# The triangle of attention's decay matrix, moved from the products to the broadcast rows

## The chip, the cores and the metric

One core of a Trainium2 chip runs the whole program in one launch. The metric is the device time of an execution in microseconds (us); the kernel before has a median of 2562.69 us over 3 runs (2562.52 to 2564.77). Work is spread over five engines that run side by side, each through its own list of instructions in order: TensorE (PE, matrix products), VectorE (DVE), ScalarE (ACT), GpSimd (POOL) and SyncE (SP, which issues the DMA transfers). An instruction can wait for a semaphore that another engine or a transfer counts up, and everything behind it on its engine then waits too.

## The reference, cut to what matters

Two layers, each an attention-like block and a feed-forward block. Only the first block is touched. Its heart, for each of 32 heads, over chunks of 128 tokens (in the reference; `dt`, `g` as named there):

```python
G = jnp.cumsum(gc, axis=-1)                      # running sum of the log decay in a chunk
scores = jnp.einsum('bhnid,bhnjd->bhnij', qc, kc)
causal = idx[:, None] >= idx[None, :]
decay = jnp.where(causal, jnp.exp(G[..., :, None] - G[..., None, :]), 0.0)
y_intra = jnp.einsum('bhnij,bhnjd->bhnid', scores * decay, xc)
```

So the decay matrix is the exponential of a difference of two running sums, and it is zero above the diagonal (the triangle). Then a root-mean-square norm, a gate and an output projection follow. There are 4 batches of 256 tokens, that is 2 blocks of 128 tokens in each batch.

## The kernel before, in words

**Rounds and units.** `attention_phase` runs 8 rounds, one for each key/value head `g` (4 query heads share it). A round is a list of 28 units `s`: 2 for k, 2 for v, 8 for q (s = 4 to 11), then 16 of gate and output projection. A unit is 12 products of 128x512 into one of two PSUM banks (L210 to L212, weights split in a high and a low part). From s = 12 on (`r = s - 12`) the core of attention is woven between the units: `PAIR0` says at which `r` each of 12 score blocks is made, `YSLOT` at which `r` each of 8 token blocks `t` gets its product with the values.

**Pairs.** A batch `b` has 2 token blocks and 3 score blocks: `p = 0` (first block with itself), `p = 1` (second block's queries, first block's keys), `p = 2` (second block with itself). With `k = 3 b + p`: PE makes the scores (L655 to L657), ACT the decay from the broadcast rows (`at_ex`, L769, L771, L776), DVE the product of both (`at_m`, L825). For `p = 0` and `p = 2` POOL then zeroes the upper triangle of `at_m` in place (`affine_select`, L890) and counts `at_mask`. PE multiplies with the values `at_xc` (L670, L672), which POOL has made (L898). An even `t` needs `p = 0` alone, an odd `t` needs `p = 1` and `p = 2`.

**The rows.** The running sums lie in DRAM (`sums`). For each round and batch, SP loads two rows, one of each token block, broadcast over all 128 partitions: `GB[b]`, called `at_g_all` in the trace, 2 x 256 KB a batch, 8 transfers a round (L632). Before, all 8 are issued behind the 4 chunks of the gate's weight slab (`in_w_g`) and ahead of the output slab (`in_w_o`), after a wait for the last `at_ex` of the round before. SP runs its rounds in a hardware loop; the other engines' rounds are written out.

**Rotation on POOL.** For the 10 units of k and q, DVE makes two rotated parts (L838 to L840, counted `at_ra`), POOL adds them (L904, counted `at_sum`), ACT copies the sum to the high part (L792), POOL subtracts for the low part (L909, counted `at_rope`). DVE may not start the rotation of number `q` before `at_sum` has `q - 1` and `at_rope` has `q - 2` of them. ACT's list at the units s = 5, 6 has the high part of one q, then a chunk of the gate's slab (`slab_hi`, L184); DVE's list has that chunk's low part (`slab_lo`, L193) ahead of the rotation of its unit. PE may not start unit `s` before `at_ra` of unit `s - 2`, which frees the PSUM bank.

**POOL's list in a round** therefore begins with the rotations of k (s = 0, 1), goes on with those of q (s = 4 to 11), and has the norm (L876, L879, L884), the triangles and the values between r = 0 and r = 12. Behind r = 12 it holds nothing until the next round.

Of the kernel before, what the change touches and what calls it, by code (L numbers as in the profile page):

```python
# [24 lines left out]
ALU = mybir.AluOpType  # L25
# [64 lines left out]
def build(nc, d, out):  # L90
    K = Core()
    with ExitStack() as ctx:
# [63 lines left out]
    + [f"{n}_{v}" for v in "abcd" for n in ("stats", "aggr", "rs", "xn", "xnT", "xh", "xl")]  # L156
    + [f"{n}_{v}" for v in "01" for n in ("dt_ld", "dt_a", "dt_v", "dt_T", "dt_c", "dt_st")]
    + [f"{n}_{v}" for v in "01" for n in ("rt_ld", "rt_a", "rt_v", "rt_T", "rt_x", "rt_g")]
    + ["at_ld", "at_rows", "at_ra", "at_rope", "at_sum", "at_qh", "at_vT", "at_v", "at_vTT", "at_xc", "at_pair", "at_e", "at_m",
       "at_mask", "at_y", "at_th", "at_gate", "at_yg", "at_sq", "at_ss", "at_p", "at_x", "at_rl"]  # L160
    + ["bc_ld", "bc_w", "bc_a", "bc_tap", "bc_cm", "bc_st0", "bc_st1", "bc_st2", "bc_st3"]
    + ["mx_ld", "mx_bc", "mx_row0", "mx_row1", "mx_row2", "mx_row3", "mx_cut", "mx_a", "mx_tap", "mx_th", "mx_cm", "mx_hsT", "mx_pt", "mx_hs",
# [382 lines left out]
def attention_phase(nc, K, d, sums, dtk, upto, left):  # L545
# [24 lines left out]
    with ExitStack() as mem:  # L570
# [45 lines left out]
        @block.sync  # L616
        def _(sp):
            sp.dma_start(cos[:, :], d["cos"]).then_inc(S["at_ld"], 16)
            sp.dma_start(sin[:, :], d["sin"]).then_inc(S["at_ld"], 16)
            sp.dma_start(gnorm[:, :], d["gnorm"]).then_inc(S["at_ld"], 16)  # L620

            def round_(g, last):
                n = N + 4 * g
                for c in range(KC):
                    load_slab(sp, n + 1, 1, g, c)
                for c in range(KC):
                    load_slab(sp, n + 2, 2, g, c)
                sp.wait_ge(S["at_e"], HEAD + PAIRS * g)
                for b in range(NB):
                    for it in range(2):  # L630
                        src = sums[b, it:it + 1, ds(REP0 * P * g, REP0 * P)].broadcast_to([P, REP0 * P])
                        sp.dma_start(GB[b][:, it, :, :].rearrange("p h n -> p (h n)"), src).then_inc(S["at_rows"], 16)  # L632
                for c in range(KC):
                    load_slab(sp, n + 3, 3, g, c)
                for c in range(KC):
                    if last:
                        load_chunk(K, sp, n + 4, c, d["w_r0"][:, c, :], P)
                    else:
                        load_slab(sp, n + 4, 0, g + 1, c)
                if last:  # L640
                    for c in range(KC):
                        load_chunk(K, sp, n + 5, c, d["w_dt1"][:, c, :], P)
            with sp.Fori(0, KV0 - 1) as g:
                round_(g, False)
            round_(KV0 - 1, True)

        @block.tensor
        def _(pe):
# [9 lines left out]

            def product(g, t):
                b = t // 2  # L660
                pe.wait_ge(S["at_mask"], HEAD + NT * g + t + 1)
                if t % 2:
                    pe.wait_ge(S["at_m"], HEAD + PAIRS * g + 3 * b + 2)
                pe.wait_ge(S["at_xc"], HEAD + NT * g + t + 1)
                pe.wait_ge(S["at_sq"], HEAD + NT * g + t)
                pe.wait_ge(S["at_yg"], HEAD + NT * g + t)
                diag = M[(3 * b + (2 if t % 2 else 0)) % 4]
                for h in range(REP0):
                    o = K.PY[:, h * D0:(h + 1) * D0]
                    mm = nc.tensor.matmul(o, diag[:, h, :], XC[t % 4][:, h, :], start=True, stop=(t % 2 == 0))  # L670
                    if t % 2:
                        mm = nc.tensor.matmul(o, M[(3 * b + 1) % 4][:, h, :], XC[(t - 1) % 4][:, h, :], start=False, stop=True)  # L672
                mm.then_inc(S["at_y"], 1)
# [62 lines left out]
        def _(act):  # L736
            act.wait_ge(S["at_ld"], HEAD + 48)

            def round_(g, last):
                n, u, m = N + 4 * g, U + SLOTS * g, T + NT * g  # L740
                for s, (kind, i) in enumerate(units):
                    for j, c in split.get(s, []):
                        hi(act, n, g, j, c, last)
                    if s in (4, 5):
                        act.wait_ge(S["at_vTT"], HEAD + 2 * g + s - 3)
                        act.wait_ge(S["at_xc"], HEAD + NT * g)
                        nc.scalar.activation(V[:, 4 * (s - 4):4 * (s - 4) + 4, :].rearrange("p t n -> p (t n)"), TB[s % 2][:, :],
                                             ACT.Copy).then_inc(S["at_v"], 1)
                    r = s - OFF
                    if r in TURN:  # L750
                        t = TURN.index(r)
                        prev = u + out_slot[t - 2] + 1 if t >= 2 else u - SLOTS + out_slot[t + 6] + 1
                        tile_hi(nc, K, act, m + t, t, prev, TB[t % 2])
                    if r in YSLOT:
                        t = YSLOT.index(r)
                        act.wait_ge(S["at_y"], HEAD + NT * g + t + 1)
                        act.wait_ge(S["at_ss"], HEAD + NT * g + t - 1)
                        nc.scalar.activation(SQ[t % 2][:, :], K.PY[:, :], ACT.Square).then_inc(S["at_sq"], 1)
                    for k in range(PAIRS):
                        if PAIR0[k] == r:  # L760
                            b, p = pairs[k]
                            jt, it = 2 * b + (p == 2), int(p > 0)
                            act.wait_ge(S["at_rows"], HEAD + 128 * (g + 1))
                            act.wait_ge(S["at_m"], HEAD + PAIRS * g + k - 1)
                            alone(act)
                            for h in range(REP0):
                                src, head = GB[b][:, it, h, :], ds(REP0 * g + h, 1)
                                if p == 1:
                                    ex = nc.scalar.activation(EX[k % 2][:, h, :], src, ACT.Exp, bias=left[:, jt, head])  # L769
                                else:  # L770
                                    rl = nc.scalar.activation(EX[k % 2][:, h, :], src, ACT.Relu, bias=upto[:, jt, head], scale=-1.0)  # L771
                            if p != 1:
                                rl.then_inc(S["at_rl"], 1)
                                act.wait_ge(S["at_rl"], HEAD + 8 * g + 2 * b + (p == 2) + 1)
                                ex = EX[k % 2][:, :, :].rearrange("p h n -> p (h n)")
                                ex = nc.scalar.activation(ex, ex, ACT.Exp, scale=-1.0)  # L776
                            ex.then_inc(S["at_e"], 1)
                    if last:
                        for t in XT_AT.get(s, ()):
                            tile_xt_hi(nc, K, act, "b", t, K.XTB[t])  # L780
                    if kind == "v":
                        act.wait_ge(K.unit_done, HEAD + u + s + 1)
                        act.wait_ge(S["at_vTT"], HEAD + 2 * g)
                        nc.scalar.activation(vT[:, i * HALF:(i + 1) * HALF], K.PJ[s % 2][:, :], ACT.Copy).then_inc(S["at_vT"], 1)
                    elif kind == "g":
                        act.wait_ge(K.unit_done, HEAD + u + s + 1)
                        act.wait_ge(K.turned, HEAD + m + before(i) + 1)
                        nc.scalar.activation(GT[i % GRING][:, :], K.PJ[s % 2][:, :], ACT.Tanh, scale=0.5).then_inc(S["at_th"], 1)
                    if 1 <= s < 13 and units[s - 1][0] in "kq":
                        q = rotation(s - 1)  # L790
                        act.wait_ge(S["at_sum"], HEAD + 10 * g + q + 1)
                        nc.scalar.activation(rotated(s - 1, KH, QH), ropeA[q % 3][:, :], ACT.Copy).then_inc(S["at_qh"], 1)  # L792
# [69 lines left out]

        @block.gpsimd
        def _(pool):
            def round_(g, last):
                m = T + NT * g
                for s, (kind, i) in enumerate(units):
                    r = s - OFF
                    if last and r == 12:
                        tiles_rstd(nc, K, pool, "b", 0, ve)  # L870
                    if r in YSLOT:
# [11 lines left out]
                        gt = GT[t % GRING][:, :].rearrange("p (h n) -> p h n", h=REP0)  # L883
                        nc.gpsimd.tensor_tensor(gt, gt, bc(rinv[t % 2][:, :], [P, REP0, D0]), ALU.mult).then_inc(K.y_ready, 1)  # L884
                    for k in range(PAIRS):
                        if PAIR0[k] == r and pairs[k][1] != 1:
                            pool.wait_ge(S["at_m"], HEAD + PAIRS * g + k + 1)
                            alone(pool)
                            mk = M[k % 4][:, :, :]
# [3 lines left out]
                    for t in range(NT):  # L893
                        if YSLOT[t] - 2 == r:
# [2 lines left out]
                            alone(pool)  # L897
                            nc.gpsimd.tensor_tensor(XC[t % 4][:, :, :], V[:, t:t + 1, :].broadcast_to([P, REP0, D0]),  # L898
                                                    bc(dtk[:, t, ds(REP0 * g, REP0)], [P, REP0, D0]), ALU.mult).then_inc(S["at_xc"], 1)
                    if kind == "k" or kind == "q":  # L900
                        q = rotation(s)
                        pool.wait_ge(S["at_ra"], HEAD + 10 * g + q + 1)
# [1227 lines left out]
```

## Time and profile before

| what | value |
|---|---|
| median of 3 runs | 2562.69 us |
| the profiled execution | 2562.39 us, span 2560.7 us |
| PE | busy 2473.7 us (97% of the span) |
| POOL | busy 1540.6 us (60%) |
| DVE / ACT | 1827.8 us (71%) / 1486.1 us (58%) |
| attention, 8 rounds | about 41 to 862 us of the span, 102.8 us a round |

The span runs from the first to the last instruction; the execution's own time is 1.7 us longer. PE is busy nearly throughout, so what it idles is what the other engines or the transfers can cost or give back. In a timeline row the numbers are start and length, then engine, line, operation, output<-input, count, and in brackets the idle time ahead of it with what ended it. Line numbers are those of the kernel before.

### The profile page before, as it was taken

What the parts mean: (1) busy time and instruction counts of PE and PEld (TensorE: products, weight loads), DVE (VectorE), ACT (ScalarE), POOL (GpSimd) and SP (SyncE); (2) the same over time, 40 slices, a digit from 0 to 9 for tenths busy, and PEclk for the clock granted to TensorE, in tenths of its full rate; (3) what the DMA queues carried; (4) which work ended last, traced back from release to release, by engine and by line L of the source; (5) the groups of instructions that cost most, each with busy time, mean ns of one, the idle gap of its engine ahead of it and who ended that gap; (6) DMA issues with size and microseconds to landing.
All of it is one profiled execution on the core that took longest, in us unless ns stands there. A gap on an engine that the chain in (4) does not pass through costs nothing.

```text
span 2560.7 us, 53900 instructions
## 1 busy us (share of the span) xinstructions
PE 2473.7 (97%) x19326; PEld 2009.8 (78%) x19326; DVE 1827.8 (71%) x2688; ACT 1486.1 (58%) x3410; POOL 1540.6 (60%) x1495
## 2 busy tenths in 40 slices
PE   5999999999999888999999999999999999999989
PEld 4878788788887677787888788778878877887777
DVE  5776766767767778668778678587687786785864
ACT  3535535445354465666765775676667657756721
POOL 1654656546556332667767677686677676676810
PEclk8999999999999989999999999999999999999999
DMA  3230230312303024323322222222232223222111
GB/s 101 43 84 29 69 79 22 83 43 49 82 26 71 29 74 160 115 67 115 101 75 83 100 92 75 94 102 96 67 113 94 76 88 104 83 82 94 59 39 49
DMA packets 93549, 199.00 MB, mean 78 GB/s; under 512 B 11248, under 2 KB 19440, under 8 KB 93296
## 3 DMA queue, kind: packets, MB, share of 16 engines
q1 hardware_dynamic: 93296, 195.64, 24.8%
q8 instruction: 157, 2.57, 0.4%
q14 instruction: 96, 0.79, 0.1%
HBM read 184.46 MB, written 11.14 MB: 76 GB/s over the span
## 4 chain that ended last, share of the span: by engine, by line
PE 56%; DVE 2%; POOL 1%; issue 1%; DMA 0%; ACT 0%; SPq 0%; POOLq 0%; DVEq 0%; ACTq 0%
PE proj L210 13%; PE proj L212 12%; PE proj L211 12%; PE core_y L1633 5%; PE core_o L1639 3%; PE turned L245 1%; PE mx_decay L210 1%; PE mx_decay L212 1%; PE mx_decay L211 1%; PE core_y L212 1%; PE core_y L210 1%; PE core_y L211 1%; PE turned L1663 1%; PE mx_normed L1663 1%; PE mx_normed L245 1%; PE core_o L1673 1%
## 5 line engine op out<-in xcount | busy, mean ns | idle before, releaser
L210 PE MATMUL proj<-slab_hi,XTL 128*128 128x512 f32 x816 | 348.3, 427 | 1.0 <-DVE mx_gate L1853 0.4
L193 DVE TENSOR_TENSOR slab_lo<-slab_raw,slab_hi 128x512 fp32r<-128x512 f32 (+2 forms) x256 | 239.2, 946 | 118.7 <-ACT slab_hi L184 117.5
L212 PE MATMUL proj<-slab_hi,XTH 128*128 128x512 f32 x816 | 320.0, 392 | 0.0
L211 PE MATMUL proj<-slab_lo,XTH 128*128 128x512 f32 x816 | 319.0, 391 | 0.0
L210 PE MATMUL proj<-XTH,slab_lo 128*128 128x512 f32 x716 | 289.9, 405 | 25.0 <-PEq L81 7.4
L212 PE MATMUL proj<-XTH,slab_hi 128*128 128x512 f32 x716 | 282.6, 395 | 0.0
L211 PE MATMUL proj<-XTL,slab_hi 128*128 128x512 f32 x716 | 282.4, 394 | 0.0
L210 PE MATMUL proj<-slab_hi,mx_otl 128*128 128x512 f32 x576 | 240.5, 418 | 3.0 <-DVE mx_otl L259 3.0
L1921 POOL TENSOR_TENSOR mx_gate<-mx_gate,mx_hd 128x512 f32<-128x512 f32 x128 | 167.4, 1308 | 102.7 <-DVE mx_hd L1824 91.9
L904 POOL TENSOR_TENSOR at_ropeA<-at_ropeA,at_ropeB 128x512 f32<-128x512 f32 x80 | 110.5, 1381 | 195.0 <-DVE at_ropeB L840 195.0
L212 PE MATMUL proj<-slab_hi,mx_oth 128*128 128x512 f32 x576 | 227.7, 395 | 0.0
L211 PE MATMUL proj<-slab_lo,mx_oth 128*128 128x512 f32 x576 | 227.2, 394 | 0.0
L184 ACT ACTIVATE slab_hi<-slab_raw 128x512 fp32r<-128x512 f32 (+2 forms) x272 | 151.7, 577 | 96.5 <-PE proj L212 77.5
L210 PEld LDWEIGHTS proj<-slab_hi,XTL 128*128 128x128 f32 x816 | 153.3, 188 | 48.0 <-issue 11.5
L211 PEld LDWEIGHTS proj<-slab_lo,XTH 128*128 128x128 f32 x816 | 153.7, 188 | 40.0 <-issue 11.5
L210 PEld LDWEIGHTS proj<-XTH,slab_lo 128*128 128x128 f32 x716 | 136.7, 191 | 58.7 <-issue 13.1
L212 PEld LDWEIGHTS proj<-slab_hi,XTH 128*128 128x128 f32 x816 | 153.1, 188 | 34.7
L1908 POOL TENSOR_TENSOR mx_xch<-mx_HS,dt 128x512 f32<-128x512 f32 x128 | 147.6, 1153 | 51.0 <-issue 51.0
L1031 DVE SCALAR_TENSOR_TENSOR mx_acc<-proj,conv_w,mx_acc 128x510 f32<-128x510 f32 (+2 forms) x192 | 143.1, 746 | 40.6 <-ACT mx_acc L1021 36.1
L212 PEld LDWEIGHTS proj<-XTH,slab_hi 128*128 128x128 f32 x716 | 136.4, 191 | 30.3
L211 PEld LDWEIGHTS proj<-XTL,slab_hi 128*128 128x128 f32 x716 | 137.0, 191 | 26.9
L1949 POOL TENSOR_TENSOR mx_hd<-mx_HS,mx_DB 128x512 f32<-128x512 f32 x128 | 144.0, 1125 | 8.3 <-issue 4.3
(415 smaller groups left out, 6672.7 us busy)
## 6 DMA issues: line engine op xcount, KB each, us to landing
mx_g_all<-sums SPq DMA_DIRECT2D x128, 512.0 KB, 3.7
at_g_all<-sums SPq DMA_DIRECT2D x64, 256.0 KB, 8.1
slab_raw<-in_w_gate SPq DMA_DIRECT2D x64, 256.0 KB, 2.9
slab_raw<-in_w_out SPq DMA_DIRECT2D x64, 256.0 KB, 2.8
slab_raw<-in_w_x SPq DMA_DIRECT2D x60, 256.0 KB, 4.7
slab_raw<-in_w_q SPq DMA_DIRECT2D x32, 256.0 KB, 2.8
slab_raw<-in_w_g SPq DMA_DIRECT2D x32, 256.0 KB, 2.9
slab_raw<-in_w_o SPq DMA_DIRECT2D x32, 256.0 KB, 5.3
```

Source lines behind the costliest of these rows:

```text
L184: nc.scalar.activation(K.SH[par][:, c, 0:width], K.RAW[c][:, 0:width], ACT.Copy, scale=scale).then_inc(K.hi_done, 1)
L193: op = nc.vector.tensor_tensor(K.SL[par][:, c, 0:width], K.RAW[c][:, 0:width], hi, ALU.subtract)
L210: nc.tensor.matmul(to[:, 0:bh.shape[-1]], al, bh, start=(c == 0), stop=False)
L211: nc.tensor.matmul(to[:, 0:bh.shape[-1]], ah, bl, start=False, stop=False)
L212: mm = nc.tensor.matmul(to[:, 0:bh.shape[-1]], ah, bh, start=False, stop=(c == KC - 1))
L904: nc.gpsimd.tensor_tensor(ropeA[q % 3][:, :], ropeA[q % 3][:, :], ropeB[q % 2][:, :], ALU.add).then_inc(S["at_sum"], 1)
L1031: nc.vector.scalar_tensor_tensor(a[:, :, k:], x[:, :, 0:SEQ - k], taps[3 - k], a[:, :, k:], ALU.mult, ALU.add).then_inc(tap, 1)
L1633: mm = nc.tensor.matmul(K.PY[part, h * P1:(h + 1) * P1], M[(2 * t + h // 4) % 4][:, h % 4, part], XCH[t % 2][:, h, :], start=True, stop=True)
L1639: nc.tensor.matmul(K.PO[:, :], CBO[:, b, :], XD[b % 2][:, :, :], start=True, stop=True).then_inc(S["mx_pof"], 1)
L1908: nc.gpsimd.tensor_tensor(XCH[t % 2][:, :, :], HS[:, t, :].rearrange("p (h n) -> p h n", h=HH1), bc(dtk[:, t, heads], [P, HH1, P1]), ALU.m ...
L1921: nc.gpsimd.tensor_tensor(GT[t % GRING][:, :], GT[t % GRING][:, :], HD[t % 2][:, :], ALU.mult).then_inc(K.y_ready, 1)
L1949: nc.gpsimd.tensor_tensor(HD[t % 2][:, :].rearrange("p (h n) -> p h n", h=HH1), hs, bc(DB[:, heads], [P, HH1, P1]), ALU.mult).then_inc(S[" ...
```

## The change

In words: for `p = 0` the triangle is no longer cut from `at_m`. POOL instead cuts it from the broadcast row of the first token block (`row_cut`): where the triangle is to be zero the row is filled with -3.0e38, from which ACT's relu and exponential make a zero. `p = 2` stays as it was, since the second block's row is also read by `p = 1`, which has no triangle. PE's wait of even `t` goes from `at_mask` to `at_m`. Round 0 loads its rows where they were loaded before, without a wait, and POOL cuts them in its units s = 2 and 3. All later rounds' rows are loaded at the end of the round before, behind the last slab (`in_w_kv` of the next round), batch by batch, each after its three `at_ex`, and POOL cuts them at r = 12 to 15. SP's loop is written out, and `at_rows` becomes one semaphore for each batch.

```diff
@@ sync
-                sp.wait_ge(S["at_e"], HEAD + PAIRS * g)
-                for b in range(NB):
-                    for it in range(2):
-                        src = sums[b, it:it + 1, ds(REP0 * P * g, REP0 * P)].broadcast_to([P, REP0 * P])
-                        sp.dma_start(GB[b][:, it, :, :].rearrange("p h n -> p (h n)"), src).then_inc(S["at_rows"], 16)
+                if g == 0:
+                    for b in range(NB):
+                        row_load(0, b)
...
+                if not last:
+                    for b in range(NB):
+                        sp.wait_ge(S["at_e"], HEAD + PAIRS * g + 3 * b + 3)
+                        row_load(g + 1, b)
...
-            with sp.Fori(0, KV0 - 1) as g:
-                round_(g, False)
-            round_(KV0 - 1, True)
+            for g in range(KV0):
+                round_(g, g == KV0 - 1)
@@ tensor, product(g, t)
-                pe.wait_ge(S["at_mask"], HEAD + NT * g + t + 1)
+                pe.wait_ge(S["at_m"], HEAD + PAIRS * g + 3 * b + (2 if t % 2 else 1))
                 if t % 2:
-                    pe.wait_ge(S["at_m"], HEAD + PAIRS * g + 3 * b + 2)
+                    pe.wait_ge(S["at_mask"], HEAD + NB * g + b + 1)
@@ scalar
-                            act.wait_ge(S["at_rows"], HEAD + 128 * (g + 1))
+                            act.wait_ge(S[f"at_row{b}"], HEAD + 32 * (g + 1))
+                            if p == 0:
+                                act.wait_ge(S["at_cut"], HEAD + NB * g + b + 1)
@@ gpsimd
+            def row_cut(g, b):
+                pool.wait_ge(S[f"at_row{b}"], HEAD + 32 * (g + 1))
+                alone(pool)
+                rows = GB[b][:, 0, :, :]
+                nc.gpsimd.affine_select(out=rows, in_=rows, pattern=[[0, REP0], [1, P]], compare_op=ALU.is_ge, fill=NEG,
+                                        base=0, channel_multiplier=-1).then_inc(S["at_cut"], 1)
...
                 for s, (kind, i) in enumerate(units):
                     r = s - OFF
+                    if g == 0 and s in (2, 3):
+                        row_cut(0, 2 * (s - 2))
+                        row_cut(0, 2 * (s - 2) + 1)
...
-                        if PAIR0[k] == r and pairs[k][1] != 1:
+                        if PAIR0[k] == r and pairs[k][1] == 2:
...
+                    if not last and r >= 12:
+                        row_cut(g + 1, r - 12)
```

POOL at the start of round 0, before (names as in the trace; the digit is the buffer):

```order
L904 TENSOR_TENSOR at_ropeA0<-at_ropeA0,at_ropeB0 128x512
L904 TENSOR_TENSOR at_ropeA1<-at_ropeA1,at_ropeB1 128x512
L909 TENSOR_TENSOR at_k_lo<-at_ropeA0,at_k_hi 128x512
L909 TENSOR_TENSOR at_k_lo<-at_ropeA1,at_k_hi 128x512
L904 TENSOR_TENSOR at_ropeA2<-at_ropeA2,at_ropeB0 128x512
L904 TENSOR_TENSOR at_ropeA0<-at_ropeA0,at_ropeB1 128x512
L909 TENSOR_TENSOR at_q_lo<-at_ropeA2,at_q_hi 128x512
```

And of the change, at the same place (L904 is now L924, L909 now L929):

```order
L924 TENSOR_TENSOR at_ropeA0<-at_ropeA0,at_ropeB0 128x512
L924 TENSOR_TENSOR at_ropeA1<-at_ropeA1,at_ropeB1 128x512
L929 TENSOR_TENSOR at_k_lo<-at_ropeA0,at_k_hi 128x512
L877 AFFINE_SELECT at_g_all0<-at_g_all0 128x512
L877 AFFINE_SELECT at_g_all1<-at_g_all1 128x512
L929 TENSOR_TENSOR at_k_lo<-at_ropeA1,at_k_hi 128x512
L877 AFFINE_SELECT at_g_all2<-at_g_all2 128x512
L877 AFFINE_SELECT at_g_all3<-at_g_all3 128x512
L924 TENSOR_TENSOR at_ropeA2<-at_ropeA2,at_ropeB0 128x512
L924 TENSOR_TENSOR at_ropeA0<-at_ropeA0,at_ropeB1 128x512
L929 TENSOR_TENSOR at_q_lo<-at_ropeA2,at_q_hi 128x512
```

Four cuts of rows now stand ahead of the first rotation of q.

POOL around r = 0 to 3 of a round, before (the last rotations of q, the first values, the first norm):

```order
L909 TENSOR_TENSOR at_q_lo<-at_ropeA2,at_q_hi 128x512
L890 AFFINE_SELECT at_m0<-at_m0 128x512
L898 TENSOR_TENSOR at_xc0<-at_V,dt0 128x512
L909 TENSOR_TENSOR at_q_lo<-at_ropeA0,at_q_hi 128x512
L876 TENSOR_SCALAR at_rinv0<-at_ss0 128x4
L879 TENSOR_TENSOR at_rinv0<-at_rinv0,minus_half 128x4
L884 TENSOR_TENSOR at_gate0<-at_gate0,at_rinv0 128x512
L890 AFFINE_SELECT at_m2<-at_m2 128x512
L898 TENSOR_TENSOR at_xc1<-at_V,dt0 128x512
L890 AFFINE_SELECT at_m3<-at_m3 128x512
```

And of the change (L876, L879, L884, L890, L898 are now L894, L897, L902, L908, L916):

```order
L929 TENSOR_TENSOR at_q_lo<-at_ropeA2,at_q_hi 128x512
L916 TENSOR_TENSOR at_xc0<-at_V,dt0 128x512
L929 TENSOR_TENSOR at_q_lo<-at_ropeA0,at_q_hi 128x512
L894 TENSOR_SCALAR at_rinv0<-at_ss0 128x4
L897 TENSOR_TENSOR at_rinv0<-at_rinv0,minus_half 128x4
L902 TENSOR_TENSOR at_gate0<-at_gate0,at_rinv0 128x512
L908 AFFINE_SELECT at_m2<-at_m2 128x512
L916 TENSOR_TENSOR at_xc1<-at_V,dt0 128x512
```

The triangles of `p = 0` (here `at_m0` and `at_m3`) are gone from this part; the one ahead of `at_xc1` stays.

## Rows read from the trace of the kernel before

**Rows 1.** Waits of PE, whole span: engine, line, what for, total, times, longest

```profile
PE core_y L670 <- issue: 7.1, 9, 0.9
```

**Rows 2.** Timeline of PE in round 1

```profile
191.83 1.13 PE L670 MATMUL core_y<-at_xc,at_m 128*128 128x128 f32 x8 [0.86 <-issue]
...
200.32 0.46 PE L670 MATMUL core_y<-at_xc,at_m 128*128 128x128 f32 x2
```

**Rows 3.** Timeline of POOL in round 1, the same stretch

```profile
188.36 1.78 POOL L909 TENSOR_TENSOR at_q_lo<-at_ropeA,at_q_hi 128x512 fp32r<-128x512 f32 x1
190.08 0.65 POOL L890 TENSOR_SCALAR_AFFINE_SELECT at_m<-at_m 128x512 f32<-128x512 f32 x1
190.69 1.05 POOL L898 TENSOR_TENSOR at_xc<-at_V,dt 128x512 f32<-128x512 f32 x1
...
199.07 1.04 POOL L898 TENSOR_TENSOR at_xc<-at_V,dt 128x512 f32<-128x512 f32 x1
```

**Rows 4.** Timeline of ACT in round 1, around the first square

```profile
192.19 0.71 ACT L184 ACTIVATE slab_hi<-slab_raw,at_gnorm 128x512 fp32r<-128x512 f32 x1
193.00 0.60 ACT L758 ACTIVATE at_sq<-core_y 128x512 f32<-128x512 f32 x1
```

**Rows 5.** Timeline of SP in round 0 (length is issue time)

```profile
42.43 0.42 SPq L620 DMA_DIRECT2D at_gnorm<-in_gnorm  x1
43.24 2.61 SPq L174 DMA_DIRECT2D slab_raw<-in_w_q  x4
...
56.29 7.25 SPq L632 DMA_DIRECT2D at_g_all<-sums  x8
```

**Rows 6.** Timeline of SP, last of these 8

```profile
62.56 0.97 SPq L632 DMA_DIRECT2D at_g_all<-sums  x1
```

**Rows 7.** DMA issues, the first (56.29): count, KB, us to landing

```profile
at_g_all<-sums SPq DMA_DIRECT2D x1, 256.0 KB, 4.2
```

**Rows 8.** DMA issues, the last (62.56)

```profile
at_g_all<-sums SPq DMA_DIRECT2D x1, 256.0 KB, 11.4
```

**Rows 9.** Timeline of POOL in round 0

```profile
62.30 1.29 POOL L904 TENSOR_TENSOR at_ropeA<-at_ropeA,at_ropeB 128x512 f32<-128x512 f32 x1 [4.25 <-DVE at_ropeB L840]
```

**Rows 10.** Timeline of ACT in round 0

```profile
63.62 0.63 ACT L792 ACTIVATE at_q_hi<-at_ropeA 128x512 fp32r<-128x512 f32 x1 [2.53 <-POOL at_ropeA L904]
64.15 0.62 ACT L184 ACTIVATE slab_hi<-slab_raw 128x512 fp32r<-128x512 f32 x1
```

**Rows 11.** Timeline of DVE in round 0

```profile
65.37 0.69 DVE L193 TENSOR_TENSOR slab_lo<-slab_raw,slab_hi 128x512 fp32r<-128x512 f32 x1
65.98 0.68 DVE L838 TENSOR_TENSOR at_ropeA<-proj,at_cos 128x512 f32<-128x512 f32 x1
...
67.38 0.68 DVE L840 TENSOR_TENSOR at_ropeB<-proj,at_sin 64x512 f32<-64x512 f32 x1
...
70.93 1.83 DVE L193 TENSOR_TENSOR slab_lo<-slab_raw,slab_hi 128x512 fp32r<-128x512 f32 x1 [0.15 <-ACT slab_hi L184]
```

**Rows 12.** Timeline of PE in round 0, first products of units s = 8 and s = 10

```profile
68.48 0.39 PE L210 MATMUL proj<-XTH,slab_lo 128*128 128x512 f32 x1
...
74.82 0.50 PE L210 MATMUL proj<-XTH,slab_lo 128*128 128x512 f32 x1 [0.74 <-DVE at_ropeB L840]
```

**Rows 13.** Stretches of the start: us, each engine's busy us, PEclk, DMA, GB/s

```profile
32.00:36.00 4.00, 0.00 (x0) 0.00 (x0) 1.53 (x5) 3.21 (x4) 0.00 (x0) 0.56 0.00 0
42.00:44.00 2.00, 2.00 (x5) 1.53 (x5) 0.00 (x0) 0.00 (x0) 0.00 (x0) 0.50 0.41 131
46.00:48.00 2.00, 2.00 (x10) 1.55 (x10) 0.69 (x1) 1.06 (x2) 0.00 (x0) 0.97 0.84 269
```

**Rows 14.** Timeline of POOL between rounds 1 and 2

```profile
243.86 1.04 POOL L884 TENSOR_TENSOR at_gate<-at_gate,at_rinv 128x512 f32<-128x512 f32 x1 [0.17 <-POOL at_rinv L879]
257.00 1.73 POOL L904 TENSOR_TENSOR at_ropeA<-at_ropeA,at_ropeB 128x512 f32<-128x512 f32 x1 [12.10 <-DVE at_ropeB L840]
```

**Rows 15.** Instructions on tile at_m: ns min/median/max, first and last start

```profile
L890 POOL TENSOR_SCALAR_AFFINE_SELECT at_m<-at_m x64: 627/635/1090, 86.9 to 851.6; 128x512 f32<-128x512 f32 x64
```

More of the change, by code:

```diff
@@ L158 @@
     + [f"{n}_{v}" for v in "01" for n in ("rt_ld", "rt_a", "rt_v", "rt_T", "rt_x", "rt_g")]
-    + ["at_ld", "at_rows", "at_ra", "at_rope", "at_sum", "at_qh", "at_vT", "at_v", "at_vTT", "at_xc", "at_pair", "at_e", "at_m",
+    + ["at_ld", "at_row0", "at_row1", "at_row2", "at_row3", "at_cut", "at_ra", "at_rope", "at_sum", "at_qh", "at_vT", "at_v", "at_vTT", "at_xc", "at_pair", "at_e", "at_m",
        "at_mask", "at_y", "at_th", "at_gate", "at_yg", "at_sq", "at_ss", "at_p", "at_x", "at_rl"]
@@ L620, in _, with row_load @@
             sp.dma_start(gnorm[:, :], d["gnorm"]).then_inc(S["at_ld"], 16)
+            def row_load(g, b):
+                for it in range(2):
+                    src = sums[b, it:it + 1, ds(REP0 * P * g, REP0 * P)].broadcast_to([P, REP0 * P])
+                    sp.dma_start(GB[b][:, it, :, :].rearrange("p h n -> p (h n)"), src).then_inc(S[f"at_row{b}"], 16)
             def round_(g, last):
```

## The prediction, made before the changed kernel had been run

> **What bounds the kernel now.** I read the page's busy times first: PE works through 97% of the span, so time is lost only where PE idles, and the question is which of its gaps the change closes or opens. The list of PE's waits, read second, has one group that belongs to the edited code: the first product with the values, L670, idles 7.1 us in 9 places, 0.9 us at most [rows 1]. Eight of these are the first product of a round (0.81 to 0.86 us each), one is the second product of round 0 (0.40 us). The timeline of PE in round 1 shows one: 0.86 us ahead of 191.83 [rows 2]. The timeline of POOL shows what ends it: L909 at 188.36, the triangle (L890) at 190.08, the values (L898) from 190.69 to 191.74, and PE starts 0.09 us behind them [rows 3]. So the triangle is on PE's path, but as the instruction ahead of the values on POOL, not by its own semaphore. The other even products have no such gap.
>
> The third look was at where POOL's new work lands. It goes to two places: r = 12 to 15 of each round but the last, and units s = 2 and 3 of round 0.
>
> **What the rounds gain.** With the triangle of `p = 0` gone, L898 starts when the triangle did, at 190.08 and not at 190.69: 0.61 us earlier, out of a gap of 0.86 us [rows 2, 3]. Over 8 rounds that is 4.9 us at most. It does not all last: the second product, at 200.32, follows the values that POOL ends at 200.11 [rows 2, 3], and these stand behind the norm, whose input is the square on ACT at 193.00. ACT ended `slab_hi` at 192.90 [rows 4], so an earlier product makes the square earlier by 0.1 us only, if ACT alone decides; then a round keeps 0.1 us and 8 rounds 0.8 us. Ends: 0.8 and 4.9 us. I take 0.45 us a round, 3.6 us, nearer to the upper end, since the values that end earlier also stop sharing time with DVE's `slab_lo` there. The odd products keep their triangle (`p = 2`) and their order; PE issues as many waits as before.
>
> **What the later cuts cost.** POOL has 12.1 us free between its last norm of round 1 (244.90) and the first rotation of round 2 (257.00) [rows 14]. Four cuts have the form of L890, 0.635 us each in the median and 1.09 us at most [rows 15]: 2.5 to 4.4 us, which fit. Their rows are asked for between r = 2 and r = 10, and the latest landing seen was 11.4 us after its issue with seven others ahead [rows 8]; here two go at a time. So I count nothing, and if that cover were gone (rows landing over 12 us late) each microsecond would go straight into the next round's rotation. ACT gets four more waits a round, on counts long reached; no row prices a wait alone, ACT is 58% busy, and I count nothing from 0 to 0.05 us each, off the path.
>
> One rule speaks against these cuts. The Trainium skill, "SBUF — State Buffer", section "Who interferes with whom", says that a DVE instruction with two SBUF inputs and a POOL instruction that reads SBUF exclude each other for the whole instruction. The trace agrees in round 0: the same `slab_lo` took 0.69 us at 65.37 and 1.83 us at 70.93, beside POOL's rotation [rows 11]. By that rule a cut holds a chunk of the next k/v slab by up to its own 0.64 us; that slab is used several units later, so the sum stays as it is.
>
> **What round 0 costs.** SP issues the 8 row transfers from 56.29 on, the last at 62.56 [rows 5, 6]. The first lands 4.2 us after its issue, at 60.5, the last 11.4 us after its own, at 73.96 [rows 7, 8]. Seven transfers of 256 KB in 13.5 us are 136 GB/s, so the landing is set by the transfers and not by SP's issue; round 0's rows are loaded at the same place as before.
>
> POOL now cuts rows 0 to 3 in units s = 2 and 3, ahead of the first rotation of q, which ran at 62.30 before and waited for DVE until then [rows 9]. POOL works in order. The last cut can start at 73.96 and takes 0.64 us, so that rotation starts at 74.6: 12.3 us late. Who waits: ACT's next instruction is the high part of this q (63.62), and behind it the chunk of the gate's slab at 64.15 [rows 10]; DVE's list at that point is this chunk's low part (65.37), then the rotation of unit s = 6, which ends at 68.06 [rows 11]; PE's unit s = 8 may not start before that, and started at 68.48 [rows 12]. There were 0.4 us to spare, so nearly all of the hold reaches PE.
>
> From POOL's start to the end of DVE's rotation, step by step: ACT's chunk ends 2.47 us after POOL's start (64.77 against 62.30), with 0.06 us for the semaphore 2.53; the low part 0.61 (65.37 to 65.98); the rotation 2.08 (65.98 to 68.06): 5.22 us. If the low part collides with POOL's next rotation, it takes 1.83 and not 0.69 us: 6.36 us. So unit s = 8 starts at 79.9 to 81.0 and not at 68.48: 11.4 to 12.5 us. I take 11.9. From there the same chain as before leads to s = 10 with its 0.74 us gap [rows 12], and PE, busy to the end, gives none of it back.
>
> The clock: when PE idled from 32 to 36 us the granted clock had a mean of 0.56, and when it worked again it was still at 0.50 (1.2 of 2.4 GHz) from 42 to 44, with 5 products in 2 us, and at 0.97 from 46 on, with 10 [rows 13]. That is 4 us of work at half speed, 2.0 us lost. The new gap of over 11 us should do the same. Ends 0 (DVE's chain hides it, since it sets s = 10) and 2.0 us; I take 0.8, nearer to 0, as the gap of 0.74 us ahead of s = 10 takes up part of it.
>
> SP's loop is written out: the first query slab's issue came 0.39 us after the transfer ahead of it, and its four issues took 2.61 us [rows 5]. Without the loop's address arithmetic they may be 0 to 0.5 us earlier, with the start of round 0 and the row transfers; I take 0.3.
>
> **The sum.** 11.9 + 0.8 - 0.3 - 3.6 = 8.8 us on the profiled execution's 2562.39 us, 2571.2 us. The median of the runs is 0.3 us above that execution: 2571.5 us.
>
> **The rivals.** A: the rows of round 0 land in time. Weight slabs moved at 269 GB/s in 46 to 48 us [rows 13]; at that rate the eight rows, 2.10 MB from 58.6 us on (the first landing less 1.9 us for its 256 KB), would be there at 66.4, POOL would be held 4.7 us and PE 3.8 to 4.9, and with the gains the time would be 2562.1 to 2563.5, no change. For it: SP no longer computes addresses between them. Against it: the same transfers, 2 KB to a partition, ran at 136 GB/s, and nothing of their form changes.
>
> B: the hold is off PE's path, and only the gain is left: 2562.39 - 0.3 - 0.8 to 4.9, so 2557.2 to 2561.3, on the median's footing 2558.8 with the gain that I took. Place: the counts that DVE and ACT wait for in units 5 and 6. For it: PE's s = 5 to 7 need nothing that is held. Against it: s = 8 follows 0.4 us behind the rotation. It decides if the last cut ends before about 62.7, and the last row would have to land 12 us earlier than it did.
>
> C: dearer. The rounds keep 0.8 us, the low part collides (12.5), and the clock costs its 2.0: 12.5 + 2.0 - 0.8 = 13.7, so 2576.1 us on the profiled execution, 2576.4 on the median. For it: ACT's dense list at r = 0 to 2 [rows 4]. Against it: all three ends at once.
>
> **How the numbers follow.** Forecast 0.74, A 0.08, B 0.06, C 0.12. The forecast's own range is 2568 to 2575. The range reaches to 2565 (a shorter hold) and 2577 (C); A and B lie below it. This measurement tells 0.2%, about 5.1 us, from no change: above 2567.8 is slower, below 2557.6 faster. Slower is the forecast but for its lowest edge, and C: 0.83. The same: A, most of B and that edge: 0.13. Faster: the best end of B and what I have not seen: 0.04.
>
> **What the profile of the changed kernel would show.** In round 0, POOL's list with four cuts of `at_g_all` that end near 74.6, the first rotation of q right behind them, and one gap of PE of about 11.5 us ahead of unit s = 8, with the granted clock at half behind it. In every round, the gap ahead of the first product at about 0.25 us. Between rounds, cuts in POOL's idle time and no new wait of PE. I am wrong if PE's gap in round 0 is under 6 us, if the cuts there do not wait for the rows, or if the later rounds get longer than 102.8 us (191.83 in round 1 to the same product one round on).

## The result, and the profile after

The changed kernel takes 2573.72 us in the median of 6 runs (2571.81 to 2577.52), the kernel before 2562.94 us in 6 runs beside it (2562.13 to 2566.61). The ratio is 1.004, 95% interval 1.003 to 1.005: 10 us slower, 8 to 13 by the interval. The forecast was 2571.5 us, with a range of 2565 to 2577.

The profiled execution of the changed kernel is the slowest of its six (2577.52 us, span 2575.3 us), 15.1 us above the one of before. Not all of that is the change, so the two traces are laid beside each other at fixed places. Attention's first product on PE stands at 43.30 us, 1.56 us later than before (41.74), behind code that nobody touched; in the runs below that start falls near 41.6 or near 43.1, whatever the kernel. The first value product of round 1 (the first product with the values, L670 before and L676 now) is 13.9 us late, that of round 7 12.6 us. Behind attention, in code that is untouched again, the difference wanders: it is 14.1 us behind one wait of PE for ACT (2.64 us, 1.41 before), 12.3 us at about 1026 us of the trace before, and 14.6 us at the end. So the change cost 13.9 - 1.56 = 12.4 us up to round 1, and gave back 1.3 us by round 7: 11.1 us (11.3 at the second value product of round 7), close to the difference of the medians, 10.8 us. The first value product of rounds 0 and 7 before, to lay beside the rows of PE below:

```profile
88.63 1.13 PE L670 MATMUL core_y<-at_xc,at_m 128*128 128x128 f32 x8 [0.84 <-issue]
...
808.74 1.13 PE L670 MATMUL core_y<-at_xc,at_m 128*128 128x128 f32 x8 [0.84 <-issue]
```

PE's waits in the changed kernel, attention alone (engine, line, what for, total, times, longest), which answer to [rows 1]:

```profile
PE proj L210 <- DVE at_ropeB L848: 19.2, 9, 12.1
...
PE core_y L676 <- issue: 4.3, 14, 0.6
```

One wait of 12.1 us is new. The waits for the values (L670 before, L676 now) went from 7.1 us in 9 places to 4.3 us in 14: smaller gaps, and more of them. The 12.1 us stand in round 0, ahead of unit s = 8. POOL's timeline there, which answers to [rows 9]:

```profile
57.12 1.74 POOL L929 TENSOR_TENSOR at_k_lo<-at_ropeA,at_k_hi 128x512 fp32r<-128x512 f32 x1
64.72 0.65 POOL L877 TENSOR_SCALAR_AFFINE_SELECT at_g_all<-at_g_all 128x512 f32<-128x512 f32 x1 [5.85 <-DMA at_g_all<-sums]
68.17 0.64 POOL L877 TENSOR_SCALAR_AFFINE_SELECT at_g_all<-at_g_all 128x512 f32<-128x512 f32 x1 [2.80 <-DMA at_g_all<-sums]
68.77 1.29 POOL L929 TENSOR_TENSOR at_k_lo<-at_ropeA,at_k_hi 128x512 fp32r<-128x512 f32 x1
72.19 0.64 POOL L877 TENSOR_SCALAR_AFFINE_SELECT at_g_all<-at_g_all 128x512 f32<-128x512 f32 x1 [2.13 <-DMA at_g_all<-sums]
75.84 0.64 POOL L877 TENSOR_SCALAR_AFFINE_SELECT at_g_all<-at_g_all 128x512 f32<-128x512 f32 x1 [3.02 <-DMA at_g_all<-sums]
76.44 2.49 POOL L924 TENSOR_TENSOR at_ropeA<-at_ropeA,at_ropeB 128x512 f32<-128x512 f32 x2
78.89 1.26 POOL L929 TENSOR_TENSOR at_q_lo<-at_ropeA,at_q_hi 128x512 fp32r<-128x512 f32 x1
```

The reader is to see four cuts that each wait for a transfer, 13.8 us of waiting in all, and the first two rotations of q right behind the last one, back to back: their inputs had been ready. Who waited for them, first on ACT, then on DVE, then on PE (these answer to [rows 10 to 12]):

```profile
77.73 0.63 ACT L800 ACTIVATE at_q_hi<-at_ropeA 128x512 fp32r<-128x512 f32 x1 [14.67 <-POOL at_ropeA L924]
78.27 0.61 ACT L184 ACTIVATE slab_hi<-slab_raw 128x512 fp32r<-128x512 f32 x1
```

```profile
78.92 1.78 DVE L193 TENSOR_TENSOR slab_lo<-slab_raw,slab_hi 128x512 fp32r<-128x512 f32 x1 [11.58 <-ACT slab_hi L184]
80.62 0.68 DVE L846 TENSOR_TENSOR at_ropeA<-proj,at_cos 128x512 f32<-128x512 f32 x1
...
82.02 0.68 DVE L848 TENSOR_TENSOR at_ropeB<-proj,at_sin 64x512 f32<-64x512 f32 x1
```

```profile
82.76 0.80 PE L210 MATMUL proj<-XTH,slab_lo 128*128 128x512 f32 x1 [12.12 <-DVE at_ropeB L848]
...
103.58 1.05 PE L676 MATMUL core_y<-at_xc,at_m 128*128 128x128 f32 x8
...
205.76 1.13 PE L676 MATMUL core_y<-at_xc,at_m 128*128 128x128 f32 x8 [0.25 <-issue]
...
214.51 0.46 PE L676 MATMUL core_y<-at_xc,at_m 128*128 128x128 f32 x2 [0.29 <-issue]
...
821.35 1.13 PE L676 MATMUL core_y<-at_xc,at_m 128*128 128x128 f32 x8 [0.23 <-issue]
```

The first row is unit s = 8, then come the first value product of round 0, the first and second of round 1, and the first of round 7. Those of round 1 answer to [rows 2]: the first gap fell from 0.86 to 0.25 us, and the second product, which had none there, now has 0.29 (in other rounds up to 0.59). ACT in round 1, around the first square, answers to [rows 4]:

```profile
206.73 0.72 ACT L184 ACTIVATE slab_hi<-slab_raw,at_gnorm 128x512 fp32r<-128x512 f32 x1
207.34 0.58 ACT L764 ACTIVATE at_sq<-core_y 128x512 f32<-128x512 f32 x1
```

Stretches around the hold (us, busy us of PE, PEld, DVE, ACT, POOL with counts, then the granted clock, the busy share of the DMA engines and GB/s) answer to [rows 13]:

```profile
72.00:74.00 2.00, 0.00 (x0) 0.00 (x0) 0.00 (x0) 0.00 (x0) 0.64 (x1) 1.00 1.01 152
74.00:76.00 2.00, 0.00 (x0) 0.00 (x0) 0.00 (x0) 0.00 (x0) 0.16 (x1) 0.83 0.63 149
...
86.00:88.00 2.00, 2.00 (x6) 1.58 (x5) 1.17 (x1) 0.63 (x1) 2.00 (x2) 0.50 0.03 8
88.00:90.00 2.00, 2.00 (x8) 1.59 (x7) 1.69 (x3) 0.00 (x0) 0.29 (x1) 0.76 0.40 131
90.00:92.00 2.00, 2.00 (x11) 1.63 (x10) 0.94 (x2) 0.15 (x1) 1.48 (x2) 1.00 0.00 0
```

PE went idle at 70.6, the clock fell to half within 74 to 76 and came back within 88 to 90, some 6 us after PE was at work again: 6 products in 2 us instead of 11. Last, POOL between rounds 1 and 2, which answers to [rows 14]:

```profile
258.05 1.04 POOL L902 TENSOR_TENSOR at_gate<-at_gate,at_rinv 128x512 f32<-128x512 f32 x1 [0.17 <-POOL at_rinv L897]
259.04 2.40 POOL L877 TENSOR_SCALAR_AFFINE_SELECT at_g_all<-at_g_all 128x512 f32<-128x512 f32 x4
271.18 1.73 POOL L924 TENSOR_TENSOR at_ropeA<-at_ropeA,at_ropeB 128x512 f32<-128x512 f32 x1 [9.74 <-DVE at_ropeB L848]
```

Here the four cuts take 2.40 us, wait for no row, and leave 9.74 us of idle time behind them.

### The profile page after: what moved, and what is told of

It reads as the page before. It is cut to its first block, busy times and chain, and to the rows that moved or that the text cites. A ratio compares the mean times of both kernels' runs of the same rounds, so it can differ in the third digit from the quotient of the medians.

```text
span 2575.3 us, 53554 instructions
## 1 busy us (share of the span) xinstructions
PE 2478.1 (96%) x19326; PEld 2013.4 (78%) x19326; DVE 1826.9 (71%) x2688; ACT 1486.2 (58%) x3410; POOL 1540.0 (60%) x1495
## 4 chain that ended last, share of the span: by engine, by line
PE 56%; DVE 2%; issue 1%; POOL 1%; DMA 0%; ACT 0%; SPq 0%; POOLq 0%; ACTq 0%; DVEq 0%
PE proj L210 12%; PE proj L212 12%; PE proj L211 12%; PE core_y L1653 5%; PE core_o L1659 3%; PE turned L245 1%; PE mx_decay L210 1%; PE mx_decay L212 1%; PE mx_decay L211 1%; PE core_y L212 1%; PE core_y L210 1%; PE core_y L211 1%; PE turned L1683 1%; PE mx_normed L1683 1%; PE mx_normed L245 1%
## 5 line engine op out<-in xcount | busy, mean ns | idle before, releaser
L1941 POOL TENSOR_TENSOR mx_gate<-mx_gate,mx_hd 128x512 f32<-128x512 f32 x128 | 167.0, 1305 | 102.8 <-DVE mx_hd L1844 91.9
L924 POOL TENSOR_TENSOR at_ropeA<-at_ropeA,at_ropeB 128x512 f32<-128x512 f32 x80 | 110.8, 1385 | 178.3 <-DVE at_ropeB L848 178.0
```

The lines of the kernel that those rows point to most:

```text
L924: nc.gpsimd.tensor_tensor(ropeA[q % 3][:, :], ropeA[q % 3][:, :], ropeB[q % 2][:, :], ALU.add).then_inc(S["at_sum"], 1)
L1941: nc.gpsimd.tensor_tensor(GT[t % GRING][:, :], GT[t % GRING][:, :], HD[t % 2][:, :], ALU.mult).then_inc(K.y_ready, 1)
```

## The experiments

The theory: all that is lost is lost in round 0, because POOL, which works in order, waits for the rows ahead of work that is ready; the rounds' gain is small, since the values' place in POOL's list, and not the triangle's, makes PE's gap. Rivals: the cuts or the new place of the loads cost it; the clock; SP's loop.

The table has the ratio to the kernel before with its interval, and, from each profile, the time from attention's first product on PE to the first value product of round 7 as a difference to the 767.0 us of before (808.74 - 41.74); this second number leaves out what happens before and after attention, and is one execution of each kernel.

| kernel | ratio, 95% interval | profile, us |
|---|---|---|
| the change | 1.004, 1.003 to 1.005 | +11.1 |
| e1: wait for all rows, no cut | 1.0036, 1.0023 to 1.005 | +8.3 |
| e2: wait for half of them | 1.0015, 1.0006 to 1.0024 | +1.2 |
| e3: SP's loop written out alone | 1.001, 1.0001 to 1.0019 | -0.2 |
| e4: round 0 as before | 0.9996, 0.9987 to 1.0005 | -2.3 |
| e5: the change, PE kept at work | 1.0032, 1.0021 to 1.0043 | +9.3 |
| e6: cuts of round 0 late | 0.9996, 0.9985 to 1.0006 | -2.3 |
| e7: e4, values first | 0.9969, 0.9960 to 0.9978 | -10.7 |
| e8: before, values first | 0.9971, 0.9961 to 0.9982 | -10.0 |

**e1, the wait alone.** In round 0 the triangles are on the scores as before, and POOL only waits (the lines that put round 0's triangle and the counts of PE and ACT back, the same in e1, e2, e4 and e7, are left out):

```diff
...
-                        row_cut(0, 2 * (s - 2))
-                        row_cut(0, 2 * (s - 2) + 1)
+                        pool.wait_ge(S[f"at_row{2 * (s - 2)}"], HEAD + 32)
+                        pool.wait_ge(S[f"at_row{2 * (s - 2) + 1}"], HEAD + 32)
+                        alone(pool)
...
```

> The change, but round 0 has its triangles on the scores as before, and POOL only waits for the four batches' rows in units s = 2 and 3. Theory (the wait for the rows is the whole loss): PE's gap ahead of unit s = 8 is 11 to 12 us, and the time is 8 to 12 us above the kernel before, like the change. Rival (the four cuts themselves, or the row loads at the rounds' ends, cost it): the gap or the loss shrinks to under 4 us.

PE's gap ahead of s = 8, then POOL (in e1, L925 is the rotation's sum and L930 the low part):

```profile
78.92 0.80 PE L210 MATMUL proj<-XTH,slab_lo 128*128 128x512 f32 x1 [10.64 <-DVE at_ropeB L848]
```

```profile
65.29 1.29 POOL L930 TENSOR_TENSOR at_k_lo<-at_ropeA,at_k_hi 128x512 fp32r<-128x512 f32 x1 [8.83 <-DMA at_g_all<-sums]
72.61 2.48 POOL L925 TENSOR_TENSOR at_ropeA<-at_ropeA,at_ropeB 128x512 f32<-128x512 f32 x2 [6.04 <-DMA at_g_all<-sums]
```

The time is as bad as that of the change within the intervals, and the gap is 10.64 us, a little under the 11 that I had set: the last cut's own 0.64 us is missing in it, and the last row came 0.8 us sooner (POOL goes on 21.96 us behind the start of unit s = 2, in the change 22.78). In the table e1 is 2.8 us better than the change; 1.5 us of that is the shorter gap, 0.75 us an earlier unit s = 2 (9.01 us behind attention's first product, and 9.76 in the profile of the change). The wait is the loss; the cuts of round 0 are not. The later rounds' cuts and loads, which e1 keeps, are put to the test in e4.

**e2, half of the wait.** As e1, with the wait at s = 2 for the first two batches only.

> As e1_wait_all, but POOL waits in round 0 for the first two batches' rows only. Theory: these land some 8 us earlier than the last, POOL's first rotation of q comes about 5 us late instead of 12, PE's gap is 4 to 5 us, and the clock falls at most briefly: 2.5 to 5 us above the kernel before. If the clock falls for a full stretch all the same: 5 to 7 us. Rival (a fixed price of the wait): as slow as e1_wait_all.

```profile
74.18 0.50 PE L210 MATMUL proj<-XTH,slab_lo 128*128 128x512 f32 x1 [4.50 <-DVE at_ropeB L848]
```

```profile
74.00:76.00 2.00, 1.82 (x6) 1.43 (x7) 1.94 (x4) 0.40 (x1) 1.73 (x2) 0.70 0.15 56
76.00:78.00 2.00, 2.00 (x6) 1.61 (x5) 1.48 (x2) 0.75 (x2) 2.00 (x3) 0.50 0.04 8
78.00:80.00 2.00, 2.00 (x10) 1.59 (x10) 1.74 (x3) 0.63 (x1) 1.74 (x2) 0.95 0.16 55
```

The gap follows the landing: 4.50 us. The clock fell all the same, but for some 3 us only. By the ratio it is 3.8 us slower (1.5 to 6.2), as expected; the profile has 1.2 us, below it. Both have the later rounds' gain of e4 in them. A fixed price of the wait would have made it as slow as e1, and it is not.

**e4, the change without its round 0 part.** Triangles on the scores in round 0, on the rows from round 1 on, loads at the rounds' ends:

```diff
...
-                    if g == 0 and s in (2, 3):
-                        row_cut(0, 2 * (s - 2))
-                        row_cut(0, 2 * (s - 2) + 1)
...
-                        if PAIR0[k] == r and pairs[k][1] == 2:
+                        if PAIR0[k] == r and (pairs[k][1] == 2 or g == 0 and pairs[k][1] == 0):
```

> The change without its round 0 part: triangles on the scores in round 0, on the rows in rounds 1 to 7, loads at the rounds' ends. Theory: no hold and no cold clock are left, and the rounds keep 0.2 us each, so 1 to 3 us below the kernel before (2560 to 2562), 11 to 14 us below the change. Rival (the later rounds' cuts or loads cost too): the same as the kernel before or slower.

```profile
74.51 0.50 PE L210 MATMUL proj<-XTH,slab_lo 128*128 128x512 f32 x1 [0.76 <-DVE at_ropeB L848]
88.46 1.13 PE L676 MATMUL core_y<-at_xc,at_m 128*128 128x128 f32 x8 [0.99 <-issue]
...
190.90 1.13 PE L676 MATMUL core_y<-at_xc,at_m 128*128 128x128 f32 x8 [0.24 <-issue]
199.95 0.46 PE L676 MATMUL core_y<-at_xc,at_m 128*128 128x128 f32 x2 [0.58 <-issue]
```

The hold is gone (no gap ahead of s = 8, the old 0.76 us ahead of s = 10). What the later rounds gain shows in the profile, 2.3 us, and cannot be told from nothing by the runs (1.0 us, from -3.3 to +1.3). The rival that their cuts or loads cost something has no row: e4 has all of them and is not slower than the kernel before beyond 1.3 us.

**e5, the change with PE kept at work.**

```diff
+                    if g == 0 and s == 8:
+                        for _ in range(46):
+                            nc.tensor.matmul(K.PY[:, :], K.XTH[:, 0, 0:P], K.XTH[:, 0, 0:SLAB], start=True, stop=True)
```

> The change, with 46 products into an unused bank on PE ahead of unit s = 8 of round 0, some 10.5 us of work inside the gap. Theory: the granted clock stays at full speed through the hold, units s = 8 and 9 run at full speed, and the time is 1.5 to 2.5 us below the change. Rival (DVE's list sets the start of s = 10 anyway, so the clock costs nothing): within 0.5 us of the change.

```profile
79.94 0.50 PE L210 MATMUL proj<-XTH,slab_lo 128*128 128x512 f32 x1 [1.43 <-DVE at_ropeB L851]
...
86.44 0.50 PE L210 MATMUL proj<-XTH,slab_lo 128*128 128x512 f32 x1 [0.75 <-DVE at_ropeB L851]
...
99.64 1.13 PE L676 MATMUL core_y<-at_xc,at_m 128*128 128x128 f32 x8 [0.23 <-issue]
```

```profile
80.00:82.00 2.00, 2.00 (x9) 1.65 (x10) 1.97 (x3) 0.64 (x2) 1.97 (x2) 1.00 0.02 6
```

The granted clock is 1.00 here and in every other 2 us from 66 to 96, and a gap of 0.75 us ahead of s = 10 is back: with PE at full speed DVE's list sets that start again, so part of what the clock took was not on the path. From unit s = 8 to the first value product it is 19.7 us (79.94 to 99.64), against 20.8 us in the change (82.76 to 103.58) and 20.4 in e1: the half clock costs 0.7 to 1.1 us. The timed difference to the change, 8.2 against 10 us, agrees but has an interval as large as itself.

**e3, the loop alone.** The kernel before with

```diff
-            with sp.Fori(0, KV0 - 1) as g:
-                round_(g, False)
-            round_(KV0 - 1, True)
+            for g in range(KV0):
+                round_(g, g == KV0 - 1)
```

> The kernel before with SP's loop written out and nothing else. Theory (the loop's address arithmetic is no cost that PE sees): within 1.5 us of the kernel before. Rival (it starts round 0 earlier): 0.3 to 0.5 us less, which shows in the profile as an earlier unit s = 2 of round 0 after the same start of attention.

SP, then PE at unit s = 2 of round 0 (answers to [rows 5]):

```profile
43.63 0.42 SPq L620 DMA_DIRECT2D at_gnorm<-in_gnorm  x1
44.10 1.85 SPq L174 DMA_DIRECT2D slab_raw<-in_w_q  x4
```

```profile
42.94 0.77 PE L210 MATMUL proj<-XTH,slab_lo 128*128 128x512 f32 x1 [2.27 <-PEq L81]
51.93 0.50 PE L210 MATMUL proj<-XTH,slab_lo 128*128 128x512 f32 x1 [1.21 <-DVE at_ropeB L839]
```

The slab's first issue follows 0.05 us behind the transfer ahead of it (0.39 before), and the four take 1.85 us (2.61 before). Unit s = 2 comes 8.99 us after attention's first product, and 9.25 before: the 0.3 us of the rival. The runs say 0.3 to 4.9 us slower, so they do not show this gain, and the 1.5 us of the theory are neither met nor excluded. Attention in this profile has no row for a loss (-0.2 us in the table); what it is stays open. The change and e1, e2 and e4 to e7 have the loop written out too.

**e6, the cuts of round 0 late.**

```diff
-                    if g == 0 and s in (2, 3):
-                        row_cut(0, 2 * (s - 2))
-                        row_cut(0, 2 * (s - 2) + 1)
+                    if g == 0 and r in (-1, 2, 5, 8):
+                        row_cut(0, (r + 1) // 3)
```

> The change, with round 0's cuts one by one just ahead of their use, at r = -1, 2, 5 and 8, when the rows have long landed. Theory: no hold, no cold clock, PE's gap ahead of s = 8 is gone; 10 to 13 us below the change, 0 to 3 us below the kernel before. Rival (the hold is not the rows' landing but POOL's extra work in round 0): still 3 us or more above the kernel before.

```profile
74.45 0.50 PE L210 MATMUL proj<-XTH,slab_lo 128*128 128x512 f32 x1 [0.74 <-DVE at_ropeB L848]
88.24 1.13 PE L676 MATMUL core_y<-at_xc,at_m 128*128 128x128 f32 x8 [0.82 <-issue]
```

The same four cuts on the same rows, behind their landing, cost nothing that shows: the profile has the -2.3 us of e4, and the runs say 1.0 us faster, from 3.8 faster to 1.5 slower. The gap ahead of round 0's first product is 0.82 us again: the cut at r = -1 pushes the values on POOL as far as the old triangle did.

**e7 and e8, the values first.** In e7 on top of e4, in e8 on the kernel before, one line of POOL's list:

```diff
-                        if YSLOT[t] - 2 == r:
+                        if (-8 if t < 2 else YSLOT[t] - 2) == r:
```

> Round 0 on the scores, rounds 1 to 7 on the rows (as e4_round0_old), and the first two values of each round made at s = 4, where POOL waits, and not at r = 0 and 2. Theory: with the values out of the way the gaps ahead of the first and second products (0.24 and 0.28 to 0.59 us a round) close too: 3 to 6 us below the kernel before.

> The kernel before, triangles on the scores, with the first two values of each round made at s = 4. Theory (the values' place in POOL's list made the gap, and the triangle's place does not matter): PE's 0.86 us gap closes in all rounds, 5 to 7.5 us below the kernel before, as good as e7_both within 2 us. Rival (the triangle itself is the late step): the gap shrinks to no less than 0.5 us, and 2 us are gained at most.

POOL in e8, round 1: the two values at s = 4, and at r = 0 the triangle with no values behind it:

```profile
162.17 2.04 POOL L898 TENSOR_TENSOR at_xc<-at_V,dt 128x512 f32<-128x512 f32 x2 [0.73 <-ACT at_V L747]
165.82 1.29 POOL L904 TENSOR_TENSOR at_ropeA<-at_ropeA,at_ropeB 128x512 f32<-128x512 f32 x1 [1.61 <-DVE at_ropeB L840]
...
190.40 0.63 POOL L890 TENSOR_SCALAR_AFFINE_SELECT at_m<-at_m 128x512 f32<-128x512 f32 x1
191.01 1.27 POOL L909 TENSOR_TENSOR at_q_lo<-at_ropeA,at_q_hi 128x512 fp32r<-128x512 f32 x1
```

And all of PE's waits of e8 from 60 to 868 us:

```profile
PE proj L210 <- DVE at_ropeB L840: 5.9, 8, 0.8
PE proj L210 <- PEq L570: 2.0, 1, 2.0
PE core_o L427 <- DVE XTL L442: 0.3, 1, 0.3
```

The one of 2.0 us stands at the end of attention. No wait for the values is left, neither of the first nor of the second product, though the triangles are on the scores. e8 is 7.4 us faster than the kernel before (4.6 to 10.0), e7 7.9 us (5.6 to 10.3), in the median 2554.37 and 2555.51 us. Both beat both kernels, and the moved triangle of e7 adds nothing that these runs can tell. By the runs e8 lies in the range expected for it, and e7, at 7.9 us, above its 3 to 6 us. The profiles show more than the closed gaps: a later round of e8 is 101.5 us long and was 102.8, 1.28 us less, where the gap was 0.81 to 0.86. Of the rest 0.20 us lies between the first and the second product (8.29 us, 8.49 before), where the kernel before has no row of idle time; what the remainder is stays open.

## Why the prediction was right, point by point

- **The hold.** The first rotation of q was to start at 74.6 us, 12.3 late. It started at 76.44; with unit s = 2 2.07 us later than before in this execution (53.06 against 50.99), that is 74.4 on the old footing. Transfers set it, as said: the last cut waited for its row, and with the wait alone (e1) or half of it (e2) PE's gap goes along.
- **The chain to PE.** From POOL's start to unit s = 8, 5.2 to 6.4 us were worked out; it was 6.32 us (76.44 to 82.76; 6.31 in e1), the long branch: the low part of the slab took 1.78 us beside POOL's low part of q and not 0.69, which is 1.1 us of the hold. The Trainium skill, "SBUF — State Buffer", section "Who interferes with whom", says that a DVE instruction with two SBUF inputs contends with a POOL instruction that reads SBUF. The trace agrees: both start at 78.9, POOL takes its 1.26 us, and DVE ends some 0.5 us behind it. I had named the rule for the later cuts alone, and had this collision as the dearer end of the hold. From unit s = 2 on, unit s = 8 is 12.2 us later than before, in the forecast 11.4 to 12.5.
- **The clock.** Predicted 0.8 us, out of 0 to 2.0; 0.7 to 1.1 us between the traces of e5, the change and e1. The half clock lasted longer than the 4 us taken from the start of the program, 6 us of PE's work, but more of that than I had thought was under DVE's list (the gap of 0.75 us in e5 is a part of it). The two misses offset each other, so that the size came out is luck in part.
- **The rounds' gain.** This term was mis-sized. 0.45 us a round was taken, nearer to the upper end of 0.1 to 0.61; from round 1 to round 7 it is 1.3 us in 6 rounds, 0.22 each (about 0.3 in four of them, 0.04 in two). The first gap fell to 0.25 us as worked out. But from the first product to the second it is now 8.73 to 9.03 us and was 8.49, so 0.24 to 0.54 us of the 0.61 were lost again, behind POOL's norm: the lower end's mechanism. The square that the norm needs started 1.17 us behind the first product's start and now starts 1.58 us behind it, since ACT works at `slab_hi` until then. Round 0 gained more than a later round, since the gap of 0.74 us ahead of s = 10 and that of 0.84 us ahead of the first product were both swallowed: neither stands in the trace of the change.
- **SP's loop.** 0.3 us were taken. e1 to e7, all without the loop, show 0.2 to 0.3 us at unit s = 2; the profile of the change does not (0.5 us later instead), in one execution. That the loop's end makes an execution faster no run shows: e3 is 0.3 to 4.9 us slower.
- **The later cuts** cost nothing that a wait of PE shows, as counted. The collision counted for them came: one chunk of the next k/v slab, at 260.93 us beside the cuts, took 0.79 us and not 0.41, with no wait behind it.
- **The rivals.** A (rows in time) fails on the cuts' waits, B (hold off the path) on PE's 12.1 us. Of C's ends one came, the collision; the clock stayed under its 2.0 us, and the rounds' 0.22 us lies between its 0.1 and the 0.45 taken, nearer to its own. Two slips of the sums decide nothing: A's own terms give 2562.3 to 2563.4 us, and C leaves out SP's 0.3 us.

The sum by measured terms, from the two traces: 12.2 us of hold and 0.5 of the later unit s = 2, 0.7 between unit s = 8 and the first value product (the clock, less the two swallowed gaps), -1.0 from there to the first product of round 1, -1.3 to that of round 7: 11.1, and the medians differ by 10.8. Against the 8.8 us of the sum, the rounds miss by 1.3, the start of unit s = 2 by 0.8 and the hold by 0.3, all the same way.

## What to carry to other kernels

A wait for a transfer costs what stands behind it in the engine's list: where the first round has no earlier round to hide its load, put the work that needs the load behind the work that is ready (e6: the same cuts, some 11 us less by the ratios). And before moving work off a path, ask which instruction the late engine really waited for: PE waited for the values behind the triangle, so moving the values, which needed nothing late, won 7 us by the runs and 10 in the trace (e8), where moving the triangle won 2 in the trace (e4) and nothing that the runs could tell.

## What the runs showed that had not been expected

After a gap of PE of 4.50 us (e2) the granted clock fell to 0.50, some 0.6 us behind PE's new start, and stayed there for some 3 us; after the gap of 12.12 us it stayed there for some 6 us of PE's work, after that of 10.64 us (e1) for some 4.5. And the eight row transfers, issued within 8 us, landed one batch (two transfers of 256 KB) every 3.45 to 4.02 us in the trace of the change, 130 to 152 GB/s. That is near the 136 GB/s read before and half of the 269 GB/s of plain slabs [rows 13], but the DMA engines were no less busy: their share is 1.01 from 72 to 74 us, at 152 GB/s, and was 0.84 at 269. Why a row costs them twice as much for each byte no run shows.
